# GpSimd's wait for a tile's landed stores, moved from the middle of the next tile to the head of the second next

### What is the reference?

```python
h = tok(x, W, b, token, pos)                       # (128, 197, 128)
h = h + s5(layernorm(h), lam, B, C, D, log_step)   # scan over the 197 positions
h = h + moe(layernorm(h), w_gating, gamma, w1, w2) # the best expert of six for each token
...
hidden = gelu(einsum('ebcd,edh->ebch', layernorm(expert_in) , w1))
expert_out = einsum('ebch,ehd->ebcd', hidden, w2)
out = einsum('ebcd,bnec->bnd', expert_out, combine) # back to the token's place, times its gate
```

### What does the change do?

The wait for landed stores moves. Before, tile k's program waited behind its second scatter for the stores of tile k-1. After, it waits ahead of its first scatter for those of tile k-2. The increment of `results_left` goes with it. Tile 1 has no such wait any more.

```diff
                 if not last:
                     pool.wait_ge(combined, k + 1)
                 pool.sem_inc(pool_passed, 1)
+                if not (fixed and k < 2):
+
+                    pool.wait_ge(stored[(v - 2) % V], (g if v < 2 else g + 1) * (16 * TJ))
+                    pool.sem_inc(results_left, 1)
                 for j in range(TJ):
                     if last:
                         pool.wait_ge(last_parts, j + 1)
...
-                    if j == 1 and not (fixed and k == 0):
-
-                        pool.wait_ge(stored[(v - 1) % V], (g if v < 1 else g + 1) * (16 * TJ))
-                        pool.sem_inc(results_left, 1)
```

### Where does the old version spend its time?

The page is one execution under the profiler, slowest core; times in us unless marked ns, Lnnn a source line. Parts: engine busy times, 40 slices in busy tenths (PEclk is TensorE's granted clock), DMA queues, the critical chain, the costliest instruction groups (busy, mean ns, idle before and its releaser), DMA issues.

```text
span 840.7 us, 21864 instructions
## 1 busy us (share of the span) xinstructions
PE 809.8 (96%) x6216; PEld 757.5 (90%) x6216; DVE 676.7 (80%) x3001; ACT 472.7 (56%) x1050; POOL 584.9 (70%) x739
## 2 busy tenths in 40 slices
PE   8999999999999999999999899999999999999980
PEld 7999999999999999999999778888888888888870
DVE  6688888888887888888889898888878887888760
ACT  3433543444434433443443587888788878887860
POOL 1377887787878877877887776666566566665576
PEclk9999999999999999999999999999999999999995
DMA  9554454445444554455440778788888888888821
GB/s 264 184 183 147 146 208 167 145 170 183 165 170 146 183 181 153 147 185 185 145 142 29 251 225 308 244 296 299 282 306 299 290 286 284 298 303 301 301 87 34
DMA packets 75597, 174.88 MB, mean 208 GB/s; under 512 B 11378, under 2 KB 50059, under 8 KB 61202
## 3 DMA queue, kind: packets, MB, share of 16 engines
q1 hardware_dynamic: 61438, 147.34, 50.4%
q0 software_dynamic: 12960, 26.26, 9.5%
q10 hardware_dynamic: 1140, 0.65, 0.3%
HBM read 77.91 MB, written 28.84 MB: 127 GB/s over the span
## 4 chain that ended last, share of the span: by engine, by line
PE 86%; issue 4%; POOL 3%; DVE 3%; DMA 3%; ACT 1%; SPq 1%; POOLq 0%; ACTq 0%; DVEq 0%
PE ps_h L528 20%; PE ps_oo L551 6%; PE ps_bu L612 5%; PE ps_h L529 5%; PE ps_oo L554 5%; PE ps_oo L553 5%; PE ps_oo L688 4%; PE ps_oo L685 4%; PE ps_oo L686 4%; PE ps_bu L617 3%; PE ps_ut L587 2%; PE ps_rank L717 2%; PE ps_h L708 2%; POOL out L1651 2%; DMA out<-xm,place_i 2%
## 5 line engine op out<-in xcount | busy, mean ns | idle before, releaser
L1651 POOL DMA_INDIRECT out<-xm,place_i x208 | 202.5, 974 | 123.8 <-DMA out<-xm,place_i 71.3
L1514 POOL DMA_INDIRECT lists<-rows,dest x197 | 197.4, 1002 | 55.1 <-issue 47.5
L824 ACT ACTIVATE u_b<-h_b,nmr,rs 128x128 f32<-128x128 f32 x197 | 81.3, 483 | 247.4 <-DVE nmr L1132 247.4
L528 PE MATMUL ps_h<-wm,xm 128*128 128x128 f32 x1568 | 207.4, 275 | 1.6 <-DMA xm<-x_main 1.4
L528 PEld LDWEIGHTS ps_h<-wm,xm 128*128 128x128 f32 x1568 | 191.1, 192 | 2.1 <-DMA xm<-x_main 1.8
L1498 POOL TENSOR_TENSOR rows<-ve,half_t 128x8 f32<-128x8 f32 (+1 forms) x50 | 82.2, 1644 | 4.2
L1460 DVE TENSOR_TENSOR hidden<-ps_ht,hidden 128x512 fp32r<-128x512 f32 x52 | 35.9, 691 | 56.5 <-ACT ps_ht L906 56.2
L529 PE MATMUL ps_h<-wt,xt 85*128 85x128 f32 x392 | 75.8, 274 | 0.0
L1460 DVE TENSOR_TENSOR hidden<-ps_bu,hidden 128x512 fp32r<-128x512 f32 x104 | 71.3, 686 | 1.3 <-ACT ps_bu L906 0.3
L905 ACT ACTIVATE hidden<-ps_bu 128x512 fp32r<-128x512 f32 x104 | 61.9, 595 | 9.2 <-PE ps_bu L688 6.5
L688 PE MATMUL ps_oo<-hidden,w_t 128*128 128x512 f32 x156 | 62.2, 399 | 0.6 <-DVE hidden L1460 0.6
(11 more groups left out here) (304 smaller groups left out, 2268.4 us busy)
## 6 DMA issues: line engine op xcount, KB each, us to landing
w_t<-w_all SPq DMA_DIRECT2D x65, 1024.0 KB, 5.3
xm<-x_main SPq DMA_DIRECT2D x47, 1024.0 KB
xm<-lists SPq DMA_DIRECT2D x39, 264.0 KB, 5.3
xt<-x_tail SPq DMA_DIRECT2D x49, 160.0 KB
xm<-lists SPq DMA_DIRECT2D x26, 132.0 KB, 3.1
out<-xm,place_i POOLq DMA_INDIRECT x208
lists<-rows,dest POOLq DMA_INDIRECT x197, 3.8
raw<-w SPq DMA_DIRECT2D x12, 256.0 KB, 5.1
```

The lines of the kernel that those rows point to most:

```text
L528: pe.matmul(ps_h[:, rows_t], xm[:, XSLOT[q], c, rows_t], wm[:, c, :], start=(c == 0), stop=False)
L824: last = act.activation(u_b[:, t, :], h_b[:, XSLOT[slot(q, 1)], t, :], ACT.Identity, bias=nmr1[:, t:t + 1], scale=rs1[:, t:t + 1])
L1514: pool.indirect_dma_start(out=lists, out_offset=bass.IndirectOffsetOnAxis(ap=dest[:, qs, t:t + 1], axis=0), in_=rows[:, qs, t, R_H:R_H + L ...
L1651: pool.indirect_dma_start(out=out, out_offset=bass.IndirectOffsetOnAxis(ap=place_i[:, v, j:j + 1], axis=0), in_=res[:, v, j, :], in_offset ...
```

### How fast was the old version?

| | us |
|---|---|
| median of 3 runs | 843.27 |
| lowest, highest | 842.88, 843.63 |
| the profiled execution | 842.55 |
| span of its instructions | 840.7 |
| TensorE busy | 809.8 |
| GpSimd busy | 584.9 |

### What was expected?

TensorE was taken to bound the kernel to about 818 us, then GpSimd's late scatters. Last scatter's end 838.03 - 824.52 = 13.5 us gain; 842.55 - 13.5 = 829.05, median forecast 829.4 us, range 828.2 to 831, with tails 827.5 to 835.

### Faster or slower?

Faster: a run takes 1.6% less time than it did.

| | before | after |
|---|---|---|
| median, us | 843.45 (842.88 to 843.82, 4 runs) | 830.27 (829.91 to 830.59, 4 runs) |
| ratio, 95% interval | | 0.9844 (0.9827 to 0.9861) |

A forecast was written before the change was run, and what follows sets the result against it.

The forecast's parts named there:

- What bounds the kernel: Whole span: TensorE's pace sets the time to about 818 us, then GpSimd alone stores for 20 us.
- The wait in mid-tile eats GpSimd's gain: Behind a tile's second scatter: GpSimd should gain 1.38 us a tile, but waits for landed stores take 1.33.
- The lag at tile 3: Start of the stage: tile 2's 2.92 us wait goes, leaving GpSimd near 18.3 us behind the combine.
- The cost of the new wait: Ahead of a tile's first scatter: 0 to 1.06 us a tile while GpSimd is behind, with 5.6 us worst landing.
- The end: Tiles 50 and 51: first scatter 0.86 us after tile 50's combine, last scatter ending at 824.52; gain 13.5 us.
- What lies beside it: Denser stores beside weight loads, slots given back and scatters beside VectorE: the effect on the loads was costed at nothing.
- The scatter beside VectorE: Scatters moved beside VectorE: 974 ns mean there against 972 with VectorE idle, so 2 ns for company.
- What would show it: Signs: tail about 7 us, store waits under 20 us; wrong if first-scatter waits exceed 1.4 us or tile 40's lag 5.
- GpSimd stays late in part: Rival, 7%: denser stores land near 7.3 us, lag stays near 10 us at tile 50; 837 to 838 us.
- nothing changes: Rival, 4%: blocking beside VectorE makes the scatter's own pace 1.62 us instead of 1.275; about 843 us.
- it gets slower: Rival, 3%: landings pass 7.3 us for good, say 8.1, so GpSimd needs 6.88 us a tile; about 867 us.
- TensorE lost nothing to later loads: Rival, 11%: TensorE loses 1 to 5 us of the gain to later loads or to VectorE; 831 to 835 us.

The follow-up runs named there:

- the late delay: The changed kernel with two 4.2 us operations added on GpSimd behind the scatters of tile 48, three tiles before the end: 836.16 us, ratio 0.9912.

### Why was the prediction right, and where it was off?

The time fell inside the range, 0.9 us over the 829.4 forecast. The sum itself was for the profiled execution, 829.05, and that execution took 830.59, 1.54 us more. The kernel's median lies 0.32 below this execution, and the forecast had been set 0.35 above the sum, so part of the nearness is luck. By its steps:

- **What bounds the kernel** stood as read: TensorE up to 818 us (its last matmul now ends near 818.8, some 1.1 us later, see below), then GpSimd's lag. The chain of waits of the kernel after is 93% TensorE.
- **The wait in mid-tile eats GpSimd's gain**: shown from both sides, by the older wait in the old place (830.46) and by lighter loads under the old wait (830.21).
- **The lag at tile 3** was forecast near 18.3 us and is 18.4. **Caught up** was forecast between tiles 16 and 24; it was at tile 18.
- **The cost of the new wait** was mis-sized. The prediction took 5.6 us as the worst delay of a landing and so at most 1.06 us a tile. Tile 14's first scatter, which waited for tile 12's stores, came 587.19 - 579.60 = 7.6 us after the end of tile 12's last scatter; their landing on record is 6.43 us behind it. That wait cost 2.48 - 0.30 = 2.2 us. The 5.6 was read rightly: 5.61 is the longest landing on record of tiles 4 to 46 before. The error was to take the worst case of before as a bound for a kernel that sends its stores out more densely and at other moments of the loads. It did no harm, since GpSimd had 37 tiles left in which to make 2.2 us good; with few tiles left it would have cost time, as the late delay did.
- **The end** was forecast as 10.8 us from tile 50's combine to the last scatter's end and measured at 11.2: the first scatter came 816.15 - 814.89 = 1.26 us after the combine, where I took 0.86 of a landing. It lies inside the bounds given (0.30 to twice 0.86). This step makes 0.41 of the 1.54 us. So the gain is 13.1 us by this stretch of the traces and 13.2 by the medians, where 13.5 was forecast.
- **The other 1.13 us** lie ahead of the change: tile 50's combine ended at 814.89 where the prediction left it at 813.76. Tile 0's was already 1.07 us later, and up to there the two programs do the same. In the three kernels of before with a delay behind tile 2, tile 0's combine ends at 489.49, 490.25 and 490.53, where it was 489.51 before and 490.58 after. So I take it for the spread of executions, not for an effect; no run here tells the two apart.
- **What lies beside it** was costed at nothing, rightly: the waits of TensorE's weight loads come to the 3.3 us of the earlier trace rows again, with VectorE as the releaser and none for a DMA. The loads did not suffer from denser stores; from 530 to 805 us they landed in at most 5.0 us where it was 8.1. No run here was made to tell why.
- **The scatter beside VectorE**: 181 of them have a mean of 973 ns, where it was 974, and the longest of all 208 takes 1.12 us in either kernel. By the rule of the Trainium skill ("SBUF — State Buffer", "Who interferes with whom") each could have been held up for the whole of a VectorE operation in a two-port mode; for scatters the trace again does not bear that out, though no row shows which operations are in that mode.
- **What would show it**: 7 us from the last matmul to the last scatter's end was forecast, and it is 826.06 - 818.80 = 7.3. That the waits for stores would fall under 20 us is borne out by the number (0.3) but not cleanly, since the profile files such waits elsewhere. The forecast idle time in front of a first scatter is there. But one of the signs of being wrong, waits ahead of a first scatter longer than 1.4 us a tile, cannot tell the cases apart: from tile 19 on these waits are 1.3 to 2.1 us, 1.7 on the mean, just because GpSimd has caught up (6.48 less the 4.80 of a tile's scatters). The lag decides: 1.25 us at tile 40, where over 5 would have been wrong.
- **The rivals**: that GpSimd stays late in part, that nothing changes, and that it gets slower are out for this kernel, and TensorE lost nothing to later loads. The slower one is real one step away: with stores one tile younger at the head it costs 110 us over before.

### What carries over to other kernels?

Ahead of a wait for a transfer, count what its engine has issued since that transfer's last part: if this is less than the landing takes when the queues are full, the wait takes the engine's slack, and a lag that the slack could have made good stays until the end. Ask for older work before moving the wait about, but only as far back as the buffers' other users allow, and check the tail first, as a lag of an engine off the critical path costs just what is left of it when the bound engine stops.

### What was unexpected in the hardware?

- **A lag with resting places.** Under the old wait, delays of 0 and 2.3 us gave one time, 843.5, and 4.2 and 8.4 another, 849.2, with mean lags one tile apart. What fits is that the wait is long when stores fall together with a weight load, and loads come once a tile, so the lag settles where a wait takes back just what GpSimd gains between two loads. The loads' part is shown (half loads free GpSimd) and so is the shift of the long landings by one tile; the settling itself is only argued, as no run moved the loads in time.
- **GpSimd's sequencer runs ahead.** It passed a wait and an increment 4.3 us, three scatters, before the scatter behind them began.
- **A scatter's end is not its landing.** A scatter is busy 0.97 us, and tile 12's stores landed 6.43 us after its last scatter's end. The Trainium skill ("Perfetto Trace Analysis", "DMA Instruction — SWDGE (GPSIMD)") says that the end which the profiler shows is that of the descriptors' making, not of the data's move; the trace agrees.
